# Holding back six part stores and gating the local operand loads by head group

**Profiler page.** How to read it: one execution, slowest core, us unless ns; L and a number is a source line. 1 busy time by engine, 2 the same in 40 slices (tenths; PEclk the granted TensorE clock), 3 DMA queues, 4 the chain that set the end, 5 groups by cost and what they waited for, 6 DMA issues and landing times. The chain is left out here.

```text
span 651.7 us, 11930 instructions; the slowest of 8 cores (645.2 to 651.7 us)
## 1 busy us (share of the span) xinstructions
PE 560.4 (86%) x4506; PEld 345.8 (53%) x4506; DVE 440.6 (68%) x1302; ACT 300.9 (46%) x542; POOL 178.5 (27%) x265
## 2 busy tenths in 40 slices
PE   0599856899999999999999999788896499999694
PEld 0367613354555555555555554465654166666563
DVE  3467786899878878778566662255477789873750
ACT  1234402555666666666676567232252043345331
POOL 2457610111101221221421558322465000000251
PEclk9889957999999999999999999698999589999797
DMA  4459996997027000000000000000026510000001
GB/s 99 119 132 178 90 98 127 168 196 169 4 78 179 2 3 2 2 1 1 3 2 2 2 4 2 1 0 0 7 75 168 164 38 4 4 1 4 1 17 57
DMA packets 41869, 35.90 MB, mean 55 GB/s; under 512 B 14304, under 2 KB 39716, under 8 KB 41812
## 3 DMA queue, kind: packets, MB, share of 16 engines
q1 hardware_dynamic: 38887, 33.30, 26.5%
q10 hardware_dynamic: 1773, 1.67, 0.9%
q0 software_dynamic: 1152, 0.17, 0.2%
HBM read 19.13 MB, written 5.43 MB: 38 GB/s over the span
## 5 line engine op out<-in xcount | busy, mean ns | idle before, releaser
L986 DVE TENSOR_REDUCE full_maxes<-full_pM 116x1 f32<-116x444 f32 (+12 forms) x421 | 221.5, 568 | 63.6 <-PE full_pM L865 32.1
L976 ACT ACTIVATE full_probs<-full_pS 116x696 f32<-116x696 f32 (+4 forms) x320 | 186.2, 629 | 129.8 <-PE full_pS L904 108.7
L862 PE MATMUL full_pM<-full_k_local,full_q_local 117*116 117x401 bf16 (+10 forms) x352 | 118.4, 348 | 1.8 <-DVE full_maxes L986 1.4
L920 PE MATMUL full_pO<-full_probs,v_far 116*32 116x348 f32 (+4 forms) x1280 | 107.5, 407 | 0.2
L904 PE MATMUL full_pS<-full_q_local,full_k_local 120*116 120x348 bf16 (+4 forms) x512 | 104.6, 282 | 2.8 <-ACT full_probs L976 2.2
L862 PEld LDWEIGHTS full_pM<-full_k_local,full_q_local 117*116 117x116 bf16 x352 | 44.1, 129 | 64.4 <-DVE full_maxes L986 55.6
L904 PEld LDWEIGHTS full_pS<-full_q_local,full_k_local 120*116 120x116 bf16 (+1 forms) x512 | 59.3, 132 | 21.6 <-ACT full_probs L976 11.0
L1333 ACT ACTIVATE band_probs<-band_pS 128x1024 f32<-128x1024 f32 (+2 forms) x40 | 37.7, 943 | 47.1 <-PE band_pS L1269 46.6
L1344 DVE CUSTOM_DVE_ANT_0 band_pM<-band_pM,mask_q 128x256 f32<-128x256 f32 (+1 forms) x138 | 52.6, 438 | 9.5 <-issue 8.8
L920 PEld LDWEIGHTS full_pO<-full_probs,v_far 116*32 116x32 f32 (+1 forms) x1280 | 25.3, 108 | 30.8 <-issue 24.1
L1268 PE MATMUL band_pS<-mask_k,identb 128*128 128x256 bf16 (+2 forms) x160 | 36.7, 273 | 5.4 <-DMA band_q_op<-band_max_parts 5.4
(11 more groups left out here) (214 smaller groups left out, 870.0 us busy)
## 6 DMA issues: line engine op xcount, KB each, us to landing
full_k_local<-k_parts SPq DMA_DIRECT2D x12, 200.5 KB
full_k_local<-k_parts SPq DMA_DIRECT2D x6, 401.0 KB
band_k_op<-band_parts_apart SPq DMA_DIRECT2D x18, 116.0 KB, 2.3
full_q_local<-q_parts SPq DMA_DIRECT2D x24, 72.5 KB
full_q_local<-q_parts SPq DMA_DIRECT2D x12, 145.0 KB
band_q_op<-proj_b_parts SPq DMA_DIRECT2D x12, 116.0 KB, 2.3
band_q_op<-band_parts_apart SPq DMA_DIRECT2D x12, 116.0 KB, 2.3
k_extra<-proj_a_parts SPq DMA_DIRECT2D x12, 111.0 KB, 6.3
```

The lines of the kernel that those rows point to most:

```text
L862: mm = pe.matmul(bank[0:QW, 0:p.width], queries(s, h, p.tile * QW, QW, rows), keys(h, p.key, p.width, rows), start=True, stop=not p.diagonal)
L920: mm = pe.matmul(pO[VW * h:VW * (h + 1), unit.lo:unit.width], v_sb[0:rows, unit.tile, g * HG + h], probs[0:rows, u % 2, h, unit.lo:unit.wi ...
L976: act.activation(probs[0:rows, u % 2, 2 * pair:2 * pair + 2, unit.lo:unit.width], pS[0:rows, pair, :, unit.lo:unit.width], ACT.Exp).then_i ...
L986: dve.reduce_max(maxes[:, p.turn, p.head * SEG_TILES + p.tile, p.part:p.part + 1], bank[0:QW, 0:p.width], AX.X).then_inc(ring_read, 1)
```

**Timings so far.**

| | before |
|---|---|
| time, median of 3 | 660.02 us (659.69 to 664.36) |
| profiled execution | 653.74 us |
| its span, slowest core (core 5) | 651.7 us |
| spans of the 8 cores | 645.2 to 651.7 us |
| PE / DVE / ACT / POOL busy | 86% / 68% / 46% / 27% |
| mean granted TensorE clock, core 5 | 0.935 |
| DMA queue of SyncE and ScalarE | 33.30 MB, 26.5% of 16 engines |

**Computes.**

```python
x = x + attn_a(layernorm(x))   # causal, full: softmax(q k^T / 4 - slope_h * distance) v, then Wo
x = x + ffn(layernorm(x))      # r * (relu(k)^2 Wv), r = sigmoid(xr Wr)
x = x + attn_b(layernorm(x))   # softmax over the keys within 64 positions to either side
x = x + ffn(layernorm(x))
```

**Modification.**

`projection.sync` gets a table of waits: ahead of the store of item 18 the queue waits until the first turn's maxima have landed (`max_loaded` at 48, three stores of 16), and so items 18 to 23 are stored behind them. The loads of the local operands were two, heads 0 to 3 and heads 4 to 15; now there are four, one for each group of four heads, each with its own semaphore, and each behind a store of maxima: group 0 behind turn 0's, group 1 behind turn 3's, groups 2 and 3 behind turn 4's. Segment 0's queries also come in four loads, after these. `second_local` is 4; `p_used` is waited for at the same unit as before, 32.

```diff
--- before.py
+++ after.py
@@ -246,7 +246,7 @@
         eng.dma_start(rows_of(c), x_rows[ch.start:ch.start + size(ch)].rearrange(
             "(j p) c -> p j c", p=ch.width)).then_inc(x_loaded[c % X_BUFFERS], 16)
 
-    def sync(sp, loads_after):
+    def sync(sp, loads_after, waits_before):
 
         if x_tiles is None:
             load_x(sp, 0)
@@ -259,6 +259,8 @@
         for it in items if order is None else [items[n] for n in order]:
             c, ch = it.chunk, chunks[it.chunk]
 
+            if it.n in waits_before:
+                waits_before[it.n]()
             if it.on_vector:
                 sp.wait_ge(dve_low_done, on_dve(it.n) + 1)
             else:
@@ -652,8 +654,8 @@
         filled = sem("filled")
 
         extra_fixed = sem("extra_fixed")
-        k_loaded = [sem(f"k_loaded{i}") for i in range(2)]
-        q_loaded = [[sem(f"q_loaded{s}{i}") for i in range(2)] for s in range(2)]
+        k_loaded = [sem(f"k_loaded{g}") for g in range(G)]
+        q_loaded = [[sem(f"q_loaded{s}{g}") for g in range(G)] for s in range(2)]
         max_loaded = sem("max_loaded")
         maxes_set = sem("maxes_set")
         s_ready = sem("s_ready")
@@ -669,12 +671,17 @@
         merge_step = sem("merge_step")
         beyond_done = sem("beyond_done")
         weights_done = sem("weights_done")
-        N_C, N_QK = 4, (1 + NPRODUCTS, 1 + 2 * NPRODUCTS)
+        N_C, N_QK = 4, 1 + NPRODUCTS
         SPLIT_STEPS = 5
 
         FILL_SPLIT = 9
 
-        HEADS = [(0, HG), (HG, H)]
+        HEADS = [(g * HG, (g + 1) * HG) for g in range(G)]
+
+        FIRST_HELD = 18
+
+        second_local = next(n for n in LOCAL_TURNS if TURNS[n].group > 0) - 1
+        MAXIMA_AHEAD = [0, G - 1, second_local, second_local]
 
         def queries(s, h, first, width, rows=FULL_ROWS):
             seg = q_extra[0:rows, 0] if s == EXTRA else q_local[0:rows, s]
@@ -775,17 +782,21 @@
                 fix_extra()
 
             sp.dma_start(ident[:], consts["ident"]).then_inc(ident_loaded, 16)
-            projection.sync(sp, {3: load_masks})
+            def maxima_in_place(n):
+                sp.wait_ge(max_loaded, 48 * (n + 1))
+
+            projection.sync(sp, {3: load_masks}, {FIRST_HELD: lambda: maxima_in_place(0)})
 
 
             projection.wait_done(sp)
-            for i in range(2):
+            for i in range(G):
+                maxima_in_place(MAXIMA_AHEAD[i])
                 load_keys(k_local, FAR_PART, NK, HEADS[i], k_loaded[i])
                 load_queries(q_local[:, 1], 1, HEADS[i], q_loaded[1][i])
-            for i in range(2):
+            for i in range(G):
                 load_queries(q_local[:, 0], 0, HEADS[i], q_loaded[0][i])
 
-            sp.wait_ge(p_used, STARTS[G])
+            sp.wait_ge(p_used, STARTS[LOCAL_TURNS[0]])
             loads = load_later(sp, later_loaded)
             sp.wait_ge(later_loaded, 16 * loads)
 
@@ -847,14 +858,13 @@
             pe.wait_ge(filled, 2)
             projection.wait_psum_read(pe)
 
-            def wait_loaded(s, first_group):
-                i = 0 if first_group else 1
+            def wait_loaded(s, g):
                 if s == EXTRA:
                     projection.wait_stored(pe, EXTRA_CHUNKS)
                     pe.wait_ge(extra_fixed, 32)
                 else:
-                    pe.wait_ge(k_loaded[i], 16 * N_QK[i])
-                    pe.wait_ge(q_loaded[s][i], 16 * N_QK[i])
+                    pe.wait_ge(k_loaded[g], 16 * N_QK)
+                    pe.wait_ge(q_loaded[s][g], 16 * N_QK)
 
             def piece_into(bank, p):
                 s, g = TURNS[p.turn]
@@ -877,7 +887,7 @@
                     mm = pe.transpose(bank[0:QW, j * P:(j + 1) * P], o_sb[:, j * QW:(j + 1) * QW], ident[:])
                 mm.then_inc(ring_ready, 1)
 
-            waited = {(EXTRA, True), (EXTRA, False)}
+            waited = {(EXTRA, g) for g in range(G)}
 
             def use_ring(use):
 
@@ -885,9 +895,9 @@
                 bank = pM[:, use.place % RING_BANKS]
                 if use.kind == "piece":
                     s, g = TURNS[use.what.turn]
-                    if (s, g == 0) not in waited:
-                        waited.add((s, g == 0))
-                        wait_loaded(s, g == 0)
+                    if (s, g) not in waited:
+                        waited.add((s, g))
+                        wait_loaded(s, g)
                     piece_into(bank, use.what)
                 elif use.kind == "turn":
                     turn_sums(bank, use.what)
@@ -921,7 +931,7 @@
                                    probs[0:rows, u % 2, h, unit.lo:unit.width], start=unit.first, stop=unit.last)
                 mm.then_inc(p_used, 1)
 
-            wait_loaded(EXTRA, True)
+            wait_loaded(EXTRA, 0)
             for at, p in enumerate(lead_pieces):
                 wait_past(pe, ring_read, at - LEAD_BANKS + 1)
                 piece_into(lead_bank(at), p)
@@ -1193,7 +1203,7 @@
             feed_forward.wait_rows(sp, len(LOCAL_CHUNKS) - 1)
             sp.dma_start(k_op[NPROD:BAND_ROWS, :, W:W + L], consts["k_fixed"][NPOS:NPOS + 3, 0:L].rearrange(
                 "r (a t) -> r a t", a=1).to_broadcast([3, H, L])).then_inc(ones_loaded, 16)
-            projection.sync(sp, {})
+            projection.sync(sp, {}, {})
 
             for g in range(1, G):
                 store_max(sp, g)
```

**After the run.** The kernel now needs 1.4% less time.

The changed kernel takes 652.39 us (median of 5 runs) against 659.69 us (median of 5), and the ratio is 0.986, with a 95% interval of 0.9822 to 0.9897. Of 660.02 us that is 9.2 us less (6.8 to 11.7), more than the 6.3 us forecast, and in the same direction. (The medians differ by 7.3 us; the changed kernel's includes an execution of 702.63 us, which the ratio leaves out.) The profiled execution took 650.97 us, its slowest core (core 0) 648.9 us, and its cores 641.6 to 648.9 us.

What follows compares the result with a forecast made beforehand. The prediction took TensorE's wait for the first turn's maxima as the bound, with the chain behind it moving up whole: 7 - 1 = 6 us, perhaps half a microsecond more at the second turn, giving 653.7 us, range 650.5 to 657.5.

Steps and rivals of the forecast that it cites:

- 7 - 1 = 6 us: First attention turn: maxima land 7 us earlier, less 1 us for earlier stores still draining; the chain behind moves up.
- It just fits: Group 0's load: begins some 8 us later, about 10 us of transfer, in time for first read at about 128.
- That also fits, barely: Group 1's load, behind turn 3's maxima: 2 MB land near 163 us, before first use near 165.
- The second turn's wait: Wait for maxima at the second attention turn: shortening it gains perhaps half a microsecond more.
- over 20 us to spare: Loads of groups 2 and 3: claimed to land over 20 us before they are needed.

Runs made afterwards that it cites:

- kernel before, second trace: The kernel before, unchanged, run once more for its trace on another chip than its first: 656.42 us.
- changed kernel's second trace: The changed kernel, six stores held, run once more unchanged on the chip of the single-part runs: ratio 0.9837 to the kernel before.

**Why the gain was forecast rightly in kind and too small in size.**

**Main cause: the held stores, alone.** With only the six stores put behind the first turn's maxima, and the local loads as they were, the kernel ran at 0.983 of the kernel before (0.9777 to 0.9884); with only the loads by head group and their gates it ran at 0.9989 (0.9956 to 1.0023). TensorE's first score matmul moved from 103.2 us (kernel before, second trace) or 103.6 us (gates alone) to 93.6 us with the hold alone, and the last store of maxima near the end of attention from 396.1 or 397.3 to 387.5 us. The prediction had this mechanism: the maxima, 4.5 KB a store, are issued at 89 to 92 us and then land late while the projection's part stores are in flight, and all that follows moves up with them. With the stores in flight the last of the first three landed 8.8 to 13.1 us after its issue (two traces of the kernel before); with six stores held, in the two such kernels that ran on one chip, after 1.8 to 2.7 us.

**The step that failed, by its size: "7 - 1 = 6 us" for the first wait.** On the chip of most experiments it measured 9.9 us. So the forecast was for 6.3 us and gave a change within 1% the larger chance (0.53), where the timed runs showed 9.2 us, 1.4% (1.0 to 1.8). The term was read from one execution in which the first matmul came at 101.1 us (median of cores; 102.17 on the slowest), and 1 us was taken off for stores still draining. (The last six part stores were read as 2.8 us apiece; they took 1.8 to 3.0 us, 2.6 on average, and nothing hangs on it.) Another execution of the same kernel had it at 103.2 us, and the waits were 8.1 to 11.4 us on its cores instead of 7.1 to 8.6. With the change on another chip the matmul came at 93.7 us with at most 0.2 us of waiting. From 103.6 us in the kernel with only the gated loads, on that chip, this is 9.9 us, not 6. In the changed kernel's first trace alone (96.0 us, with waits of 1.1 to 3.4 us) was something lost to stores still draining, and there the term came out at 5.1 us between medians of cores. How many stores are held sets the place: none 103.6, four 97.1, six 93.7 us on one chip. Eight, on another chip, gave 93.6 us, no earlier: no core waited for the maxima any more, and TensorE had its pieces of maxima to finish until then.

The two profiled executions by themselves would have told the wrong size: 2.8 us between them, against 9.2 us from the timed runs. That of before lay 5.5 us under its quickest timed run. A second trace of it, on another chip, had a first wait that ended 2 us later, which may be part of that; the rest isn't shown by any trace, and so the 9.2 us of the first pair may hold something that isn't the change's. The gain itself doesn't rest on that pair: on the chip of most experiments it was 655.7 to 645.9 us.

**"It just fits" for the load of the first four heads' local operands (group 0): half wrong.** The forecast let the local loads begin 8 us later, near 112 us. In the changed kernel's first trace they began at 116.8 us (median), 14 us later, and seven of eight cores waited for group 0's queries, 0.7 to 3.3 us at 127 to 131 us. Behind waits of 2.2 to 3.3 us TensorE's granted clock was 0.70 to 0.84 from 130 to 140 us on five of them; a sixth stayed at 1.00 behind 2.8 us. Wait and clock together lengthened the time between two stores of maxima from 19.6 to 23.1 us, 3.5 us given back. The one core whose load began at 112.69 us had no wait, its clock stayed at 1.00, and its span was 641.6 us, 10.1 us under its span before. On the other chip the load began at 112.7 us and cost next to nothing. With four stores held it began at 107.0 us and no core waited; with eight, all did.

**"That also fits, barely" for the next four heads (group 1): nearly right.** In the changed kernel's first trace four of eight cores waited 0.35 to 0.93 us for these queries at 166 to 169 us, and the time between the stores of turns 3 and 4 was 19.7 instead of 19.2 us; in the second trace one core waited, 0.33 us.

**The second turn's wait, put at half a microsecond:** it was 0.8 to 1.6 us before, and is gone. The time between the stores of turns 1 and 2 fell by 1.3 to 1.6 us (20.8 and 21.2 to 19.6), in every changed kernel.

**The cost not foreseen: turn 5's maxima.** The forecast gave the late groups "over 20 us to spare", and their own loads are in time. But the gates move everything behind them later, the next stages' loads too: those began at 181 to 187 us in the two traces of the kernel before, at 173 to 176 us with the hold alone, and at 201 to 212 us in the two of the changed kernel. Turn 5's maxima, stored at 210 to 220 us, now land among them: the last of the three stores landed after 5.7 to 8.0 us, and after 1.7 us in the kernel before and with the hold alone. In the changed kernel's second trace TensorE stood 1.2 to 2.8 us near 219 us and the time between the stores of turns 5 and 6 was 47.7 instead of 45.6 us; with the hold alone it was 45.6. The hold alone pays 2.6 us at turn 2's maxima instead. By these traces the gates exchange one loss for another of about the same size; no run moved the next stages' loads by themselves.

So in the pair on different chips (kernel before, second trace, against the change, second trace) the sum of medians is -9.5 us at the first matmul, -1.6 at the second turn, -0.3 at the third, +0.2 at the fourth and +2.1 at the sixth: -9.1 us, against -8.4 at the last store of maxima. In the first pair of traces it is -5.1 at the first matmul, -1.3, +3.3 where the load of group 0 was late, +0.6 and +0.8: -1.7 us, against -1.8 at the last store of maxima. The first wait was worth more than forecast and the losses behind it were not in the sum at all; they pull opposite ways, so that the time stayed near the forecast is in part luck.

On the first wait, the Trainium skill, "DMA: Bandwidth & Descriptors", section "Queues, rings and completion order", says that an engine takes turns between queues packet by packet, and that a transfer's semaphore increment lands only after every earlier write of that DMA engine, whatever its queue. The traces agree in effect: the small stores on GpSimd's queue landed 4.1 to 13.1 us after their issue in the first turn of the kernel before, while SyncE's stores were in flight, and after 1.6 us in quiet. Which of the two, the turns or the write order, makes the wait, no run here tells apart.

On the clock, the Trainium skill, "TensorE: Matmul & The Clock Gate", section "What's actually happening", says that TensorE's clock has two levels, 1.2 and 2.4 GHz, and falls to the lower one when it idles. The trace agrees: the granted clock was 0.50, the lower level, in the kernel before from 85 to 100 us, where TensorE was first paced by VectorE's reductions and then waited for the first maxima, and its mean was 0.70 to 0.84 over the 10 us behind waits of 2.2 to 3.3 us on five cores. On another core it stayed at 1.00 behind 2.8 us.

**What to carry to other kernels.**

When the critical path ends in a small store or load, look at what is queued on other queues when it is issued, and hold back transfers whose readers come much later until it has landed. Then find the first reader of what was delayed: here, with four stores held, no core waited for the delayed load but the first matmul came 3.4 us later than with six; with six the load was late in one execution and nearly in time in another; with eight it was late on every core and the matmul came no earlier. No timed run tells the three apart with certainty. Before a gate is kept for the good it does at one place, follow what it pushes later, to the next small transfer that it will meet.

**What the runs showed of the hardware.**

- How long a DMA instruction occupies SyncE's queue tells of the backlog: the last six part stores took 0.9 to 3.6 us each to issue in the kernel before (most of them over 2), while others were in flight, and 0.36 to 0.71 us in the changed one, after the hold.
- A short issue isn't a short transfer: six stores (1.2 MB) issued within 3.3 us held up the next loads, which wait for them, until 112.7 to 118.5 us in the changed kernel's first trace, 17 to 22 us after the first of them. On core 0 only 65 to 71 GB/s were moved from 100 to 110 us at a DMA share over 1.
- TensorE waits near 219 us in the changed kernel's second trace were in some cores followed by a mean granted clock of 0.91 over 220 to 240 us (waits of 1.60, 1.73 and 1.76 us) and in others by 1.00 (1.57 and 1.97 us); the wait's length alone did not decide it.
- Two traced executions of the same kernel, on different chips, differed mainly at the first wait: the first matmul at 101.1 against 103.2 us, median of cores, and the last store of maxima at 393.9 against 396.1.
